# Key rows loaded in two halves of the heads, and another order of a step's DMAs

**Trace summary.** One profiled execution on the slowest core, in us unless ns is written; L12 is line 12 of the kernel. 1 busy time (PEld: TensorE's weight loads), 2 busy tenths in 40 slices (PEclk: granted clock), 3 DMA queues, 4 the chain that ended last, 5 costly groups with the idle time before them and its releaser, 6 DMA issues.

```text
span 1935.1 us, 38092 instructions
## 1 busy us (share of the span) xinstructions
PE 1687.5 (87%) x10530; PEld 1284.9 (66%) x10531; DVE 1232.5 (64%) x2778; ACT 940.1 (49%) x1538; POOL 949.7 (49%) x844
## 2 busy tenths in 40 slices
PE   3789788998988898889898845999999999999998
PEld 2456566666666666666665633777777778777776
DVE  3567688888888888888888765444444444444443
ACT  2357577776767686777776762222112122222221
POOL 4364666767676676767675432222222222222222
PEclk8789899999999999999999976999999999999999
DMA  5535536353544545463635314333333333333332
GB/s 161 115 91 149 118 94 139 92 131 86 132 99 112 119 108 123 98 133 94 137 91 130 133 38 147 50 50 50 50 50 50 50 48 51 50 50 50 50 50 42
DMA packets 138334, 174.73 MB, mean 90 GB/s; under 512 B 15024, under 2 KB 125872, under 8 KB 130224
## 3 DMA queue, kind: packets, MB, share of 16 engines
q1 hardware_dynamic: 111984, 137.93, 30.0%
q0 software_dynamic: 25728, 35.67, 10.8%
q10 hardware_dynamic: 576, 0.56, 0.1%
HBM read 102.98 MB, written 70.59 MB: 90 GB/s over the span
## 4 chain that ended last, share of the span: by engine, by line
PE 42%; DMA 17%; issue 11%; ACT 10%; SPq 8%; DVE 5%; POOL 1%; ACTq 0%; POOLq 0%; DVEq 0%
DMA scores_mem<-q_parts 14%; PE ps_job L1570 11%; PE ps_st L1533 9%; PE ps_st L1551 9%; SPq L494 4%; PE ps_sm L1542 3%; PE ps_sm L1385 3%; PE ps_job L1350 2%; ACT att_mem L739 2%; PE ps_sm L1560 2%; DMA out_rows<-ysb,xb 2%; DVE stage_mem L939 2%; PE ps_st L1368 1%; ACT stage_mem L768 1%; PE ps_job L1396 1%
## 5 line engine op out<-in xcount | busy, mean ns | idle before, releaser
L699 POOL DMA_INDIRECT out_rows<-ysb,xb x136 | 212.1, 1559 | 537.9 <-DVE ysb L1292 510.3
L969 DVE TENSOR_REDUCE mx<-ps_sm 128x2 f32<-128x512 f32 x512 | 332.3, 680 | 124.5 <-PE ps_sm L1385 123.4
L925 ACT COPY gu_T<-ps_sm 128x512 f32<-128x512 f32 x136 | 79.9, 587 | 585.3 <-PE ps_sm L1542 585.3
L1267 DVE CAST xb_T<-ps_sm 128x256 fp32r<-128x256 f32 x136 | 57.7, 424 | 421.4 <-PE ps_sm L1560 421.4
L739 ACT ACTIVATE att_mem<-ps_st 128x1024 f32<-128x1024 f32 x256 | 262.5, 1039 | 88.8 <-PE ps_st L1368 88.1
L1385 PE MATMUL ps_sm<-scores_mem 96*128 96x256 bf16 x1024 | 194.2, 295 | 120.9 <-DMA scores_mem<-q_parts 100.5
L1570 PE MATMUL ps_job<-wd_all,gu_T 128*128 x1088 | 257.2, 379 | 0.8 <-ACT gu_T L925 0.8
L1533 PE MATMUL ps_st<-wg_high,xb_T 128*128 x544 | 215.2, 436 | 20.1 <-issue 17.7
L1385 PEld LDWEIGHTS ps_sm<-scores_mem 96*128 96x128 bf16 x1024 | 90.7, 102 | 202.8 <-issue 71.7
L1570 PEld LDWEIGHTS ps_job<-wd_all,gu_T 128*128 128x128 f32 x1088 | 196.0, 190 | 22.1 <-issue 1.0
L594 POOL TENSOR_TENSOR mid_mem<-stage_mem 128x512 f32<-128x512 f32 x64 | 81.0, 1265 | 257.1 <-ACT stage_mem L726 253.0
(11 more groups left out here) (155 smaller groups left out, 3282.4 us busy)
## 6 DMA issues: line engine op xcount, KB each, us to landing
scores_mem<-k_parts SPq DMA_DIRECT2D x192, 128.0 KB, 5.4
xb<-sorted_rows SPq DMA_DIRECT2D x136, 136.0 KB, 2.1
k_parts<-stage_mem SPq DMA_DIRECT2D x32, 384.0 KB, 2.8
q_parts<-stage_mem SPq DMA_DIRECT2D x32, 384.0 KB, 2.8
scores_mem<-q_parts SPq DMA_DIRECT2D x32, 384.0 KB, 8.0
stage_mem<-in_xT SPq DMA_DIRECT2D x32, 256.0 KB, 4.0
scores_mem<-q_parts SPq DMA_DIRECT2D x32, 256.0 KB, 8.7
mid_mem<-in_xT SPq DMA_DIRECT2D x32, 256.0 KB, 4.9
```

The lines of the kernel that those rows point to most:

```text
L699: pool.indirect_dma_start(out=out, out_offset=bass.IndirectOffsetOnAxis(ap=xb[:, n.par, ROW_ID:ROW_ID + 1].bitcast(U32), axis=0), in_=ysb[ ...
L969: v.tensor_reduce(mx[:, :, h], ps_sm[h % 2][:], AX.X, ALU.max).then_inc(v_max.sem, 1)
```

**Starting point.**

| | before |
|---|---|
| time, median of 3 runs (lowest to highest) | 1937.95 us (1935.07 to 1957.09) |
| profiled execution, its span | 1937.04 us, 1935.1 us |
| busy over the span: PE, DVE, ACT, POOL | 87%, 64%, 49%, 49% |
| busy from 600 to 900 us: PE, DVE, ACT, POOL | 268.76, 256.81, 220.60, 210.07 us |
| DMA share and granted TensorE clock from 600 to 900 us | 0.50, 0.97 |
| landing of a key store, of a query store (384 KB) | 2.8, 2.8 us |
| landing of one key load (128 KB; six a batch) | 5.4 us |
| landing of the first and the second query load (384, 256 KB) | 8.0, 8.7 us |
| x load (L438) and residual load (L447), in the step shown below | issued at 626.69 and 627.39 us |
| ScalarE reads that x (L780) | from 638.76 us on |

**Reference program.**

```python
q = apply_rope(proj(Wq, bq), rope)
k = apply_rope(proj(Wk, bk), rope)
v = apply_rope(proj(Wv, bv), rope)
scores = jnp.einsum('bhqd,bhkd->bhqk', q, k) / math.sqrt(hd)
probs = jax.nn.softmax(scores, axis=-1)
out = jnp.einsum('bhqk,bhkd->bhqd', probs, v)
```

**Change tried.** The key rows are loaded in two calls, each with six transfers of half the size (8 of the 16 heads). The first half has moved one stage earlier, behind the key store of the same step; the second half stays in the next step and follows the query loads, which now stand first. The loads of x and of the residual stand behind those, and the x1 store stands ahead of the query store. Each half has its own semaphores; TensorE waits for the second half ahead of head 8.

```diff
-    "st_k st_q k q sk1 sk2 sq1 sq2 a_k a_q ck0 ck1 cq0 cq1 g_k g_q",
-    "ld_k ld_q v ms0 ms1 ...
+    "st_k ld_k0 st_q k q sk1 sk2 sq1 sq2 a_k a_q ck0 ck1 cq0 cq1 g_k g_q",
+    "ld_q ld_k1 v ms0 ms1 ...
...
-            def load_keys(b):
+            def load_keys(b, half):
                 if b.there:
                     if b.has(2):
-                        sp.wait_ge(pe_st.sem, pe_st.of(b.back(2)))
+                        sp.wait_ge(pe_st.sem, pe_st.of(b.back(2), 4 * (half + 1)))
                     sp.sem_inc(sp_waits_passed, 1)
                     sp.wait_ge(k_stored.sems[b.par], k_stored.of(b))
-                    kv = k_parts.rearrange("x (i h) t -> (x i) (h t)", h=NH)
+                    kv = k_parts.rearrange("x (i h) t -> (x i) h t", h=NH)
+                    heads = slice(half * NH // 2, half * NH // 2 + NH // 2)
                     for n, part in enumerate((0, 0, 0, 1, 1, 2)):
-                        sp.dma_start(
-                            k_rows[n * HD:n * HD + HD, b.par].rearrange("p h t -> p (h t)"),
-                            kv[part * HD:part * HD + HD, :]).then_inc(k_loaded.sems[b.par], 16)
+                        sp.dma_start(k_rows[n * HD:n * HD + HD, b.par, heads],
+                                     kv[part * HD:part * HD + HD, heads]).then_inc(k_loaded[half].sems[b.par], 16)
...
             def step(s):
                 n = s.batch
+                load_queries(n("ld_q"))
+                load_keys(n("ld_k1"), 1)
                 load_x(n("ld_x"))
                 load_residual(n("ld_res"))
-                load_keys(n("ld_k"))
-                load_queries(n("ld_q"))
                 load_max(n("ld_mx"))
                 store_keys(n("st_k"))
+                load_keys(n("ld_k0"), 0)
+                store_x1(n("st_x1"))
                 store_queries(n("st_q"))
-                store_x1(n("st_x1"))
...
                     if h == 0:
                         pe_.wait_ge(q_loaded.sems[b.par], q_loaded.of(b))
-                        pe_.wait_ge(k_loaded.sems[b.par], k_loaded.of(b))
+                        pe_.wait_ge(k_loaded[0].sems[b.par], k_loaded[0].of(b))
+                    if h == NH // 2:
+                        pe_.wait_ge(k_loaded[1].sems[b.par], k_loaded[1].of(b))
```

More of the change, by code:

```diff
@@ L308, in build @@
         q_stored, k_stored = transfer("q_stored"), transfer("k_stored")
-        q_loaded, k_loaded = transfer("q_loaded", 3), transfer("k_loaded", 6)
+        q_loaded, k_loaded = transfer("q_loaded", 3), [transfer(f"k_loaded{x}_", 6) for x in range(2)]
         max_loaded = transfer("max_loaded", 2)
@@ L463, in store_keys @@
                     if b.has(1):
-                        sp.wait_ge(k_loaded.sems[b.back(1).par], k_loaded.of(b.back(1)))
+                        for x in range(2):
+                            sp.wait_ge(k_loaded[x].sems[b.back(1).par], k_loaded[x].of(b.back(1)))
                     sp.sem_inc(sp_waits_passed, 1)
```

**Effect.** Change in run time: -4.6%.

| | before | after |
|---|---|---|
| time, median | 1936.78 us (4 runs) | 1850.83 us (4 runs, 1849.19 to 1855.67) |
| ratio, 95% interval | | 0.9537, 0.9471 to 0.9604 |
| profiled execution, its span | 1937.04, 1935.1 us | 1852.46, 1850.6 us |
| granted clock over the span (1 is 2.4 GHz) | 0.951 | 0.967 |

A forecast was written before the change was run, and what follows sets the result against it. The prediction took TensorE, the busiest engine, stopped once a step by late query rows, as the bound: 1938 us minus 57 (1.9 us a step in about 30 steps) is about 1880 us, range 1858 to 1915.

The forecast's parts named there:

- the rows would be there two microseconds early: Batch loop, ahead of head 0: queries land near 636 us, two microseconds before TensorE asks.
- the slip of the query store: Sync engine's queue: with the x1 store ahead, the query store slips from 624.85 to about 626.3 us.
- 7.0 us, 5.0 at 154 GB/s and 2 of latency: Query loads after the query store lands: 768 KB take 5.0 us at 154 GB/s, plus 2 us of latency.
- the clock was put at nothing: TensorE in the batch loop: the prediction counts only waiting time and has no term for its clock.
- the 57 forecast: Whole kernel: gain of 57 us, from 1.9 us a step in about 30 steps.
- 1.9 us a step: TensorE's wait for query rows, 2.4 us a step, goes; VectorE catches part, leaving a gain of 1.9 us.
- the ceiling of 72 us: TensorE's wait for query rows: 2.4 us a step in about 30 steps, 72 us at most.
- The rival that did not come true: Late x and slipped query store hold ScalarE and TensorE 4 us a step: about 2000 us; slower by over 2% 0.06.

The follow-up runs named there:

- the split alone: Kernel after, with x, residual and second key half loaded ahead of the queries again, first half still behind the key store: 1868.88 us.

**Why the prediction had the cause right and the size too small.**

**The main cause.** TensorE waited once a step for the query rows, which can be loaded only after the query store has landed, and all the keys were loaded in the same time ahead of them. The change took the keys out of that time: half are loaded earlier, behind the key store, and half come behind the queries, with a wait of their own only ahead of the ninth head. The whole trace's wait of TensorE's products for these rows fell from 100.5 us to 13.7, which is 86.8 us, and the time by 86 us. That the two are so close is in part luck: other waits took some of it back, and the clock of TensorE added some, as told below. The runs show the cause by degrees. With 768 KB of keys to bring in with the queries the kernel took 1937 us, and 1960 with another order of the DMAs alone; with 384 KB of them, 1868.9 us in the old order and 1868.2 in the new one; with none, 1850.8 us, or 1851.2 with x loaded first. From the landing of the query store to the last row that the first head waits for it was 12.8 and 12.1 us, then 9.5 and 8.7, then 6.6 and 6.9 (means of 20 steps), and TensorE's wait was 2.4 to 2.5, then 0.6 to 0.7, then 0.0 us a step.

**Right: the rows would be there two microseconds early.** The prediction put the slip of the query store at 1.5 us and the queries' landing two microseconds ahead of TensorE's question. In the step shown the store slipped by 1.55 us, and the last queries landed near 644 us where TensorE asked at 646.04; as a mean of 20 steps the rows were there 1.6 us early. For the time from the landing of the store to the last query row the prediction had 7.0 us, 5.0 at 154 GB/s and 2 of latency. The sum was good enough: 6.6 us were measured. Its two parts were not measured apart.

**Wrong: the clock was put at nothing.** The profiled spans differ by 84.5 us, 27.5 more than the 57 forecast: 14.6 of these lie in the 21 steps between 300 and 1000 us, 10.0 in the six steps ahead of them, 2.9 at the ends. In the 21 steps it was this step of the prediction that failed. The prediction forecast 1.9 us a step, the wait of 2.4 us less a fifth, 0.5 us, that VectorE would catch. The fifth was about right: from the busy times of TensorE between 300 and 1000 us (618.22 and 652.81 of 700 us) a step of 33.05 us had 29.19 us of work and 3.86 idle, and one of 30.46 us has 28.41 and 2.05. So 1.81 us of idle time went: the 2.38 us of waiting, less 0.57 in other waits that came in its place, for ScalarE and GpSimd more than for VectorE. But the steps became 2.60 us shorter, since 0.78 us of work went as well, though not one product was left out. That is the clock, which has no term in the prediction. Over the 21 steps the gain was 54.5 us where 1.9 us a step makes 39.9.

Between 300 and 1000 us TensorE's granted clock was 0.97 on average before; it fell to 1.2 GHz 14 times, for 3.4 us each, in 21 steps, and after it was at 2.4 GHz throughout. With the wait filled by four products of no use, and no transfer moved, it stayed at 2.4 GHz in all but one of those steps, and the kernel was 0.8% faster (interval 0.4 to 1.2%), some 16 us. So the waits were what pulled the clock down, and their end gave this back as well. Over the whole span the same 10,530 products took 24.6 us less after than before (1687.5 and 1662.9 us), an estimate of the clock's part; the other 59.9 us between the two spans are idle time that went. The Trainium skill (TensorE: Matmul & The Clock Gate, HAM oscillation — how this bites in real kernels) tells of a kernel in which a wait for DMA in each tile throttles the engine again, so that each next tile starts cold. This trace agrees in kind, not in how often: 11 of 21 steps had a fall before, and none after.

**Wrong: the ceiling of 72 us.** The prediction took the mean wait between 300 and 1000 us, 2.4 us in 21 steps, for all of some 30 steps. The six steps ahead of that stretch, the last of them up to the first head at 306 us, waited 3.7, 3.1, 5.5, 6.0, 2.8 and 2.7 us, 4.0 on average, and they alone gave 21.4 us of the gain, where 1.9 us a step makes 11.4. In four of the steps in that time one more transfer, a quarter of the first expert weights, is issued between the query store and the rows. The whole trace had the right sum, 100.5 us in 32 waits.

**The rival that did not come true.** The prediction's strongest way to a slower kernel was x arriving too late for ScalarE. It is a little late, 11.3 us in 20 of the steps, and TensorE waits for ScalarE in its turn, 12.8 us in 21 of them. But with x loaded first again the kernel took 1851.2 us, the same: those waits were then 1.6 us, and TensorE's waits for VectorE's maxima 17.2 in place of 7.9. So that part of the new order neither costs nor gives. The order without the split is what can lose: with the keys whole behind the queries, this queue loaded nothing while the query store landed, the same 1,536 KB had to come after it, the query store itself was issued later, and the kernel was 1.0% slower (interval 0.6 to 1.4%).

**Open.** With the keys cut into two halves that both stay ahead of the queries, the kernel was 0.7% faster, and the DMA share fell from 0.49 to 0.43 with the same bytes. Why was not tried, and the size of the transfers is not all of it: with the same 64 KB loads the share is 0.44 with the split alone and 0.49 in the kernel after. The three falls of the clock that began some 21 us behind the first head followed waits of 1.75 us for VectorE's maxima; why these waits are there was not looked into.

**What to carry to other kernels.**

When an engine waits for data that a store has to land first, sort the bytes by what may start before that store has landed: those cost little if they are issued before it or while it lands (here 512 KB made the rows 0.3 to 0.8 us later), and what comes behind it is paid for (768 KB of keys there, 5.5 us). Splitting a load so that the part needed first comes early, and the rest behind what is urgent with a wait of its own where it is used, took 86 us from 1937; the same reordering without the split took nothing off. For a ceiling, add up the waits over the whole trace and not over its quiet middle, and look at the granted clock in the waits' neighbourhood: here TensorE also worked more slowly behind its waits.

**What the runs showed of the hardware that had not been expected.**

Waits of TensorE of 1.7 to 3.3 us in steps of 33 us were enough for its clock to fall to 1.2 GHz. Of the 14 falls before, between 300 and 1000 us, eleven came with a wait of 2.1 to 3.3 us for the query rows and three just behind one of 1.75 us for VectorE; ten other waits for the rows, of 1.0 to 3.0 us, brought none. Where the waits were 0.6 to 0.7 us on average, it fell once or twice in the 700 us, each time with one of the longest, 1.8 to 2.6 us. Added products that nobody needs made the kernel 0.8% faster. And twelve key loads of 64 KB in place of six of 128 KB, in the same place, went with a lower share of time in which the DMA engines are busy, 0.43 where it was 0.49, at about the same GB/s (112 and 113).
